# Giving every engine of a fused MoE–SSM–MoE layer a written interleaving plan

**Profile.** How to read it: one execution, slowest core, us unless ns; L and a number is a source line. 1 busy time by engine, 2 the same in 40 slices (tenths; PEclk the granted TensorE clock), 3 DMA queues, 4 the chain that set the end, 5 groups by cost and what they waited for, 6 DMA issues and landing times.

```text
span 1402.2 us, 19047 instructions
## 1 busy us (share of the span) xinstructions
PE 1030.9 (74%) x4256; PEld 596.0 (43%) x4257; DVE 783.5 (56%) x3056; ACT 626.4 (45%) x1369; POOL 585.7 (42%) x602
## 2 busy tenths in 40 slices
PE   5674999781887886887764828768867887699970
PEld 2231555451545544545442324344444454355540
DVE  5943555510274476585577676765765855244425
ACT  3312555342625635636526324365456354255540
POOL 0673144604141043253254462554664264745540
PEclk9857999995898898999985957999989999899995
DMA  9112233331112012112011020121121021344425
GB/s 280 66 57 60 64 84 83 93 86 43 48 40 63 24 34 76 39 46 63 27 31 41 17 73 24 36 62 35 46 68 36 24 66 50 87 121 126 115 81 177
DMA packets 109302, 94.25 MB, mean 67 GB/s; under 512 B 16992, under 2 KB 97504, under 8 KB 108928
## 3 DMA queue, kind: packets, MB, share of 16 engines
q1 hardware_dynamic: 92352, 57.92, 15.5%
q0 software_dynamic: 16832, 35.03, 8.1%
HBM read 48.58 MB, written 48.63 MB: 69 GB/s over the span
## 4 chain that ended last, share of the span: by engine, by line
PE 48%; DVE 21%; ACT 14%; issue 8%; POOL 4%; DMA 3%; SPq 1%; DVEq 0%; ACTq 0%; POOLq 0%
PE bank L615 12%; PE bank L624 9%; PE bank L421 6%; PE bank L900 4%; PE bank L634 3%; POOL rows_by_expert L522 3%; ACT arena L647 3%; DVE arena L433 3%; PE bank L952 2%; ACT arena L728 2%; DVE arena L739 2%; PE bank L940 2%; PE bank L629 2%; PE bank L956 2%; ACT arena L1057 2%
## 5 line engine op out<-in xcount | busy, mean ns | idle before, releaser
L522 POOL DMA_INDIRECT rows_by_expert<-arena x256 | 255.9, 1000 | 229.7 <-DVE arena L515 148.9
L615 PE MATMUL bank<-WUG,arena 128*128 x568 | 315.3, 638 | 29.3 <-DVE arena L671 28.4
L671 DVE TENSOR_TENSOR arena<-arena,bank 128x256 f32<-128x256 f32 x284 | 119.0, 420 | 362.3 <-ACT arena L653 350.7
L624 PEld LDWEIGHTS bank<-WDT,arena 128*128 128x128 f32 x1136 | 164.8, 203 | 343.3 <-issue 343.1
L624 PE MATMUL bank<-WDT,arena 128*128 x1136 | 206.9, 308 | 136.2 <-ACT arena L647 135.6
L647 ACT ACTIVATE arena<-bank 128x512 f32<-128x512 f32 (+2 forms) x294 | 171.6, 584 | 130.4 <-PE bank L634 109.2
L700 POOL DMA_INDIRECT results_by_token<-arena x142 | 140.0, 986 | 162.0 <-ACT arena L647 119.7
L653 ACT ACTIVATE arena<-bank,arena 128x256 f32<-128x256 f32 x284 | 135.0, 476 | 154.2 <-PE bank L615 153.5
L421 PE MATMUL bank<-WAT,arena 128*128 128x512 f32 x256 | 140.9, 649 | 34.1 <-ACT arena L428 32.8
L428 ACT ACTIVATE arena<-bank 128x512 f32<-128x512 f32 x128 | 76.0, 596 | 196.4 <-PE bank L421 190.7
L720 POOL DMA_INDIRECT arena<-results_by_tile,arena x128 | 129.9, 1015 | 70.0 <-issue 36.0
(11 more groups left out here) (198 smaller groups left out, 1373.4 us busy)
## 6 DMA issues: line engine op xcount, KB each, us to landing
arena<-rows_by_expert SPq DMA_DIRECT2D x284, 66.0 KB
results_by_tile<-arena SPq DMA_DIRECT2D x142, 64.0 KB, 1.6
arena<-results_by_token SPq DMA_DIRECT2D x8, 1024.0 KB, 6.1
rows_by_expert<-arena POOLq DMA_INDIRECT x256, 2.3
layer<-arena SPq DMA_DIRECT2D x8, 512.0 KB
out<-arena SPq DMA_DIRECT2D x8, 512.0 KB, 3.5
results_by_token<-arena POOLq DMA_INDIRECT x142, 2.3
rows_by_expert<-no_rows SPq DMA_DIRECT2D x4, 528.0 KB, 7.8
```

What stands on the lines that cost most here:

```text
L522: pool.indirect_dma_start(xg[2 * n + half_of(g)], bass.IndirectOffsetOnAxis(ap=slots[k % 4][:, t, c:c + 1], axis=0), X[:, g * GT + t, :], ...
L615: pe.matmul(B[s % 2][:, :], ev[:, (slot - L_UP) % EV, E_XT], WUG_[:, bass.ds(expert_of(j) * (2 * F), 2 * F)], start=True, stop=True).then_ ...
L624: last = pe.matmul(B[2][:, E_Y], ev[:, (slot - 1) % EV, P + c * P:P + (c + 1) * P], WDT_[:, bass.ds(expert_of(j) * (2 * D) + c * D, D)], s ...
```

**Starting point.**

| | before |
|---|---|
| median of three runs | 1404.38 us |
| profiled execution | 1404.09 us, span 1402.2 us |
| TensorE (PE) busy | 1030.9 us, 74% of the span, mean granted clock 0.87 |
| VectorE (DVE) busy | 783.5 us, 56% |
| ScalarE (ACT) busy | 626.4 us, 45% |
| GpSimd (POOL) busy | 585.7 us, 42% |
| chain that ended last | PE 48%, DVE 21%, ACT 14%, issue 8%, POOL 4%, DMA 3% |

**Task.**

```python
x = x + 0.5 * ffn(layernorm(x))          # 8 experts, best 2 of them per token
x = x + attn(layernorm(x))               # selective scan along each sequence
x = x + 0.5 * ffn(layernorm(x))

# ffn: router, choice, experts
gate_hidden = einsum('nh,erh->ner', x, W_A)            # W_A 8 x 64 x 128
topk_scores, topk_idx = top_k(sqrt(sum(gate_hidden ** 2)), 2)
topk_w = softmax(topk_scores)
y_e = (silu(W_B gate_hidden) * (W_up x)) @ W_down      # 128 -> 256 -> 128
out = sum of the two chosen y_e, weighted by topk_w

# attn: projection 128 -> 644 (z, x_ssm, B, C, dt), then for each token
h = clip(dA * h + x_t B_t, -10, 10);  y_t = C_t h      # 4 heads, 64 x 64 state
y = layernorm((y + x_ssm * Dparam) * silu(z)) @ out_proj, clipped, normalized again
```

**Modification.** The periods, the ticks and the table go. Each engine's program is now the mixer (and the first routes of groups 4 to 7) as a backbone with a call of `fill()` between its steps, and a written plan, one string per engine, that says for every such place which steps of the other streams come there. The letters of TensorE are u (first product of an expert tile), b (its transposes and second product), r (second route), c (bound check); those of the others are alike, with o the output of a group on VectorE and y the indexed stores of expert results on GpSimd, g the gathers. The expert work of one slot is split on TensorE, ScalarE and SyncE into two streams that advance by themselves. The gaps between runs, counted in slots, go from 0, 14, 0 to 7, 7, 7. The output of a group and the row statistics get buffers of their own, the weighing of gathered rows is split in four parts, and some waits are added where the lockstep had kept the order.

```diff
-GAP = [0, 14, 0]
-L_UP, L_HT, L_DN, L_STORE = 2, 4, 5, 7
+GAP = [7, 7, 7]
+L_UP, L_HT, L_DN, L_END = 2, 4, 5, 6
...
-LAST_SLOT = START[3] + RUN_TILES[1] + L_STORE
+LAST_SLOT = START[3] + RUN_TILES[1] + L_END
...
 class Fill:
 
 
-    def __init__(self, step):
-        self.step, self.n = step, 0
-
-    def __call__(self, period, tick):
-        while self.n < slots_at(period, tick):
-            self.step(self.n)
-            self.n += 1
+
+    def __init__(self, plan, **streams):
+        self.places, self.streams = iter("".join(plan.split()).split("|")), streams
+        self.n = {letter: 0 for letter in streams}
+
+    def step(self, letter):
+        function, steps = self.streams[letter]
+        function(self.n[letter])
+        self.n[letter] += 1
+
+    def __call__(self):
+        for letter in next(self.places, ""):
+            self.step(letter)
 
     def rest(self):
-        while self.n < LAST_SLOT:
-            self.step(self.n)
-            self.n += 1
+        for place in self.places:
+            for letter in place:
+                self.step(letter)
+        for letter, (function, steps) in self.streams.items():
+            while self.n[letter] < steps:
+                self.step(letter)
+
+
+PLAN_PE = """
+bbbbuuuuu||||||||u|||||||||bu||||||b||||bubu|bb||b||||u||||bu|ubu||||bubububu|bububububububububububububububububu
+bububububububububububububububububububububububububububububububububububububububububububuuuuuuububbbbbbubububububub
+ububububububububububububububub|bu|b|||buu||||buubu||||bu||||bu|||||bu||bu|||bcubububcubu|bu|bu|||bububub|u|||bru
+bu||||br||||br|||||br||rur|||bruurbubrubrub|cubu||b||brucu|||bubu|burbub||||br||||ru|||||br||rur|||bruurbubrubru
+b|cubu||b||brucu|||bubuuuuuuu|brbrbbb||||r||||r|||||r||rr|||rrrc|||||rc||||r||||r||||r|||||r||rr|||rrrrc|||||rc|
+|||u||||||||rr|||||rr||rr|||brbububrbubrubrucbu|b||b||rucu|||bubu|buubu||||brub||||bru|||||br||bru|||bruurbrburu
+rbu|b|ru|c||buubu|||bububrucbububu|brubu||||br||||br|||||br||rur|||bruurbrburucbuubbububrucbuburburbubrburubrbur
+ubrurrrbububububrububububububububububububububuuuuuuububbbbbbububububububububuubbbububuuububbubbububububububububu
+bububububububububububububububububububububububububububububububububububububububububububububuuuuubbb
+"""
...
             elif half == 0:
                 pe.wait_ge(r["x2_ready"], g + 1)
                 pe.wait_ge(m["exps_ready"], min(g + 2, GROUPS))
+                pe.wait_ge(r["placed"], k)
+                pe.wait_ge(m["checked"], g + 1)
...
+                after(act, e["ug_made"], up_to(slot - EV))
...
+        def route2_dve(ch, n):
+            g, step = divmod(n, 15)
+            if step == 0:
+                route_stats(ch, 1, g)
+            elif step < 9:
+                route_reduce(1, g, step - 1)
+            elif step == 9:
+                route_max(ch, 1, g)
+            elif step == 10:
+                route_choose(ch)
+            elif step == 11:
+                route_onehot(ch, 1, g)
+            elif step == 12:
+                route_scores(ch)
+            elif step == 13:
+                route_place(ch, 1, g)
+            elif g in (CUT - 1, GROUPS - 1):
+                tables(ch, 2 + half_of(g))
+                start_counts(ch)
+
+        def route2_pool(n):
...
-        def mix_act_weigh(g):
+        def mix_act_weigh(n):
+
+            g, part = divmod(n, 4)
             act.wait_ge(arrived[g % 2], (g // 2 + 1) * 16 * GT * K2)
-            for c in range(K2):
-                for t in range(GT):
+            for t in range(2 * part, 2 * part + 2):
+                for c in range(K2):
                     row = G[:, g % 2, t, c, :]
                     last = act.activation(row, row, ACT.Copy, scale=WR[:, g * GT + t, c:c + 1])
             last.then_inc(m["weighed"], 1)
...
         def mix_pe_cum(g):
             pe.wait_ge(m["decay_ready"], g + 1)
+            after(pe, m["checked"], g)
+            if g >= 2:
+                pe.wait_ge(r["placed"], GROUPS + g - 1)
...
+        def outs_dve(ch, n):
+
+            g, step = divmod(n, 4)
+            if step == 0:
+                mix_out(ch, g)
+            elif step == 1:
+                mix_out_stats(ch)
+            elif step == 2:
+                mix_out_norm(ch)
+            else:
+                mix_x2(ch, g)
...
+        def check_dve(ch, n):
+            g, step = divmod(n, 2)
+            if step == 0:
+                mix_k(ch, g)
+            else:
+                mix_bound(ch, g)
...
-            fill = Fill(experts_pe)
+            fill = Fill(PLAN_PE, u=(experts_pe_up, LAST_SLOT), b=(experts_pe_batch, LAST_SLOT), r=(route2_pe, 11 * GROUPS), c=(check_pe, 2 * GROUPS))
...
             route_pe_rank(0, GROUPS - 1)
-            for g in range(GROUPS + 1):
-                p = MIX0 + g
-                now_, last_ = g < GROUPS, g > 0
-                fill(p, 4)
-                if now_:
-                    mix_pe_T(g, 0)
-                    mix_pe_T(g, 1)
-                    fill(p, 5)
-                    mix_pe_dt(g, 0)
-                    mix_pe_dt(g, 1)
-                    fill(p, 6)
-                    mix_pe_bcT(g)
-                    fill(p, 8)
-                    mix_pe_project(g, 0)
-                    mix_pe_project(g, 1)
-                    mix_pe_cum(g)
-                    fill(p, 9)
-                    mix_pe_cb(g)
-                if last_:
-                    fill(p, 10)
-                    route_pe_T(1, g - 1, 0)
-                    fill(p, 11)
-                    route_pe_T(1, g - 1, 1)
+            for g in range(GROUPS):
+                for half in range(2):
+                    fill()
+                    mix_pe_T(g, half)
+                for half in range(2):
+                    fill()
+                    mix_pe_dt(g, half)
+                fill()
+                mix_pe_bcT(g)
+                for n in range(2):
+                    fill()
+                    mix_pe_project(g, n)
+                fill()
+                mix_pe_cb(g)
+                fill()
+                mix_pe_cum(g)
                 for t in range(CHUNKS):
-                    fill(p, 12 + 2 * t)
-                    if now_:
-                        if t < CHUNKS - 1:
-                            mix_pe_project(g, 2 * t + 2)
-                            mix_pe_project(g, 2 * t + 3)
-                        mix_pe_state(g, t)
-                        mix_pe_y(g, t)
-                    if last_:
-                        route_pe_gate(1, g - 1, 2 * t)
-                        fill(p, 13 + 2 * t)
-                        route_pe_gate(1, g - 1, 2 * t + 1)
-                fill(p, 20)
-                if now_:
-                    mix_pe_yT(g, 0)
-                    fill(p, 21)
-                    mix_pe_yT(g, 1)
-                    mix_pe_bound(g)
-                    fill(p, 24)
-                    mix_pe_out(g, 0)
-                fill(p, 25)
-                if last_:
-                    route_pe_rank(1, g - 1)
-                if now_:
-                    fill(p, 26)
-                    mix_pe_out(g, 1)
-                    mix_pe_last(g)
+                    if t < CHUNKS - 1:
+                        fill()
+                        mix_pe_project(g, 2 * t + 2)
+                        fill()
+                        mix_pe_project(g, 2 * t + 3)
+                    fill()
+                    mix_pe_state(g, t)
+                    fill()
+                    mix_pe_y(g, t)
+                for half in range(2):
+                    fill()
+                    mix_pe_yT(g, half)
+                for half in range(2):
+                    fill()
+                    mix_pe_out(g, half)
             fill.rest()
...
+            fill = Fill(PLAN_DVE, e=(experts_dve, LAST_SLOT), r=(lambda n: route2_dve(ch, n), 15 * GROUPS), c=(lambda n: check_dve(ch, n), 2 * GROUPS),
+                        o=(lambda n: outs_dve(ch, n), 4 * GROUPS))
...
+            fill = Fill(PLAN_POOL, y=(experts_pool, LAST_SLOT), r=(route2_pool, GROUPS * GT * K2), g=(gather, GROUPS * GT * K2))
```

More of the change, by code:

```diff
@@ L129, in batches, with up_to @@
     return BATCHES[slot]
+def up_to(slot):
+    return sum(max(0, min(slot - START[r] + 1, RUN_TILES[r % 2])) for r in range(4))
 class Fill:
-    def __init__(self, step):
-        self.step, self.n = step, 0
-    def __call__(self, period, tick):
-        while self.n < slots_at(period, tick):
-            self.step(self.n)
-            self.n += 1
-    def rest(self):
-        while self.n < LAST_SLOT:
-            self.step(self.n)
-            self.n += 1
+    def __init__(self, plan, **streams):
[8 more added lines that the diff above has]
+            self.step(letter)
+    def rest(self):
+        for place in self.places:
[4 more added lines that the diff above has]
+                self.step(letter)
@@ L437, in route_stats, with route_max @@
                 v.wait_ge(loaded_x[g // 2], 16)
-            row_stats(ch, [X[:, g * GT + t, 0:D] for t in range(GT)], mv_r)
```

(144 more changed lines are left out.)

338 lines of the change are left out of this document (100 added, 238 removed).

**Effect.** Run time went down by 14.2%.

The changed kernel takes 1206.7 us (median of four runs, 1202.39 to 1207.3) against 1405.33 us of the kernel before: a ratio of 0.8575, 95% interval 0.8544 to 0.8605. The profiled execution has a span of 1204.2 us, 198.0 us less than before.

What follows compares the result with a forecast made beforehand. The prediction took the lockstep to set the mixer's pace, TensorE being busiest overall. It summed 1404 + 20 + 50 - 176 = 1298 us, a little less for the hole's wait for stored results: 1290 us, range 1220 to 1355.

Steps and rivals of the forecast that it cites:

- the lockstep: Middle of the kernel: said to set the pace, 97 us per mixer group, with no engine full there.
- The 75 us per group: Mixer: with steps freed from the lockstep, a group was estimated at 75 us where it was 97.
- 176 us saved over eight: Mixer: eight groups, each 22 us shorter, were to save 176 us.
- the 15 us that it put on top: Mixer: the estimate was 75 us per group, with VectorE's work per group near 60 us.
- 42 fewer expert slots: Mixer: the eight groups were to lose some 42 expert slots, 106 us of TensorE's work.
- the moved tiles priced as added time: Outside the mixer: 22 slots moved ahead were to add about 20 us, 20 moved behind 50 us.
- one 80 us window: Hole between first experts and mixer: TensorE busy 45 us of 80, 35 us idle for moved tiles to fill.
- The way to slower: Mixer: in-order engines stand at expert or route steps, groups stay at 97 us, about 1465 us; chance of slower 0.07.

**Why the prediction was wrong in size.**

**The cause.** The gain is the order of the steps in the engines' in-order streams, and it needs the new places of the expert steps and those of output, route and check together, with gathers that fit them. The changed code with the order of the kernel before took 1418.7 us, with the new plans 1206.7 us: 212 us. With only the expert steps (and the gathers and the weighing) in their new places it took 1342.3 us, 76 us less than with the old order; with only output, route and check (and the gathers and the weighing) 1353.8 us, 65 us less. That makes 141 us with the gathers counted in both, and the other 71 us come only when both are there. (The gaps between runs went with the experts' places.) What the gathers and the weighing bring alone wasn't run; with output, route and check in new places and all else in the old order, moving them too made the difference between 1457.7 and 1353.8 us. The place where it shows is VectorE in the mixer: in the old order it stood without work for 295.9 us of 792.5 us, with one half 241.8 us or 231.1 us, with both 113.6 us of 587.4 us.

**How it works.** An engine that stands at a step whose input isn't there holds everything behind it. In the run with output, route and check in new places and experts and gathers in the old, VectorE stood 36.6 us at one addition; reductions of the route stood behind it, their input was written by 809.3 us, and they ran from 842.6 us on. The Trainium skill (TensorE: Matmul & The Clock Gate, section "Architectural detail: the array is 16× 32×32, not 1× 128×128") calls the queues of ScalarE and VectorE strictly first in, first out. This trace agrees.

In the old order the same table put an expert slot on all engines at once, so VectorE came to the multiply before ScalarE had the SiLU (119.9 us of waiting in the mixer), and came to the mixer's own steps with nothing put ahead of them. The new plan lets an expert multiply come later than the product that it belongs to (20.0 us of waiting), and puts pieces of the last group's route and output where VectorE would wait for the mixer. One wait taken away alone is mostly given back at the next step: with only the multiplies one slot later, 83 us of waiting for the SiLU went from the mixer, VectorE's idle time there fell by 19 us, and the kernel gained 19 us.

**What set the pace of the mixer.** The prediction had TensorE as the busiest engine and the lockstep as what sets the pace between the first experts and the end. That held: with the same work in another order the groups lie 72 us apart where they were 97, VectorE is busy for 81% of the mixer (473.8 of 587.4 us) where it was 64%, and TensorE for 86% where it was 75%. Which of the two bounds the mixer now isn't shown: VectorE's idle time there fell by 167 us and TensorE's by 110 us (192.2 to 82.2 us). The Trainium skill (Perfetto Trace Analysis, "Identifying the Most-Contended Engine") says that the matmuls' busy share is no good measure of how close TensorE is to its limit, that the share of its weight loads is one (beside the share of its peak rate that is used), and that for VectorE the busy share is a fair one. By the weight loads VectorE would be the fuller of the two in the mixer, with 64% against 44% before and 81% against 51% after; no run here tests it.

**The 75 us per group were right, two of the reasons not.** The forecast was 75 us for a group, 176 us saved over eight; it is 72 us, and the mixer is 190 us shorter. Of VectorE's work the forecast was right (near 60 us a group; 59 us measured), but the 15 us that it put on top were not worked out from anything, so that the sum hit is partly luck. The forecast also counted on 42 fewer expert slots between the mixer's steps. It was 18 tiles, and the old kernel with the same split of its tiles (89 ahead, 92 within, 104 behind) took 1411.3 us, no gain at all. And it said that the plan newly lets a group's mixer start while the output and route of the group before are under way. The old lockstep did that too, in the same period; what is new is where in the period they stand.

**The step that failed: the moved tiles priced as added time.** The sum put 20 us ahead of the mixer and 50 us behind it. Measured were 27 us less ahead and 19 us more behind, so 78 us of the 92 us by which the sum missed (it saved 106 us, and the span fell by 198 us) lie here; the mixer has the other 14. Two things were wrong. First, letters of the plan were counted, among them those of the gaps between runs, seven slots on either side, which hold no tile: 10 more tiles came ahead, not 22, and 7 more behind, not 20. (The rest of the difference isn't worked out.) At 2.53 us the 7 tiles make 18 us, near the 19 us measured behind. Second, the idle time that the tiles ahead could fill was read from one 80 us window (35 us, of which 6 us lie in the mixer already), while TensorE was idle 68.6 us of the 248.2 us between 100 us and the mixer's start. The new plan, which runs the experts there in one block, leaves 19.6 us of 221.2 us idle, at a granted clock of 0.96 where it was 0.87: TensorE's busy time grew by 22 us with the 10 tiles, and its idle time fell by 49 us. That is the order too. The old kernel with the same 10 tiles more ahead took 6 us longer there, and with the experts alone in their new places that stretch took 223 us.

**The way to slower** (an engine that stands at an expert or route step holds the mixer, the groups stay at 97 us, and the time is 1465 us, though its own terms, 1404 + 20 + 50, make 1474) didn't come with the new plans, which fit the chip. It came in one mixed order: output, route and check in new places with experts, gathers and weighing in the old took 1457.7 us, with the groups some 103 us apart. There GpSimd, not waiting but busy with the stores of a route, kept a group's gathers back, and the mixer stood for 36.6 us. The mechanism is real, and with the gathers moved too it was gone (1353.8 us).

**What to carry to other kernels.**

When several in-order engines run interleaved streams, look for the waits of the engine with the most small steps, stretch by stretch, and ask what else could stand ahead of each; moving one kind of step alone gives little, because the engine only arrives earlier at the next missing input. Don't judge such a change one half at a time: here the halves brought 76 and 65 us and the whole 212 us, and one inconsistent mix lost 39 us. When you read waits by stretch, look at where the longest one lies: a wait that ends at the edge of a stretch belongs to the one before. When you price moved work, count what really runs (tiles, not slots) and sum the idle time over the whole stretch that it moves into, not over its worst window.

**What the runs showed of the hardware.**

TensorE's busy time fell by 36 us (1030.9 to 994.6 us) for the same products, along with a mean granted clock that went from 0.87 to 0.91. A good half of that, 20 us, is the products of the expert tiles (719 to 699 us); the router's (L421 before, L458 after) didn't get faster (140.9 to 142.8 us). Between 300 and 400 us the changed kernel's TensorE was busy for 92.6 us and granted 1.00, the upper of its two levels (2.4 GHz) throughout. Between 600 and 700 us, where no expert tile runs, it was busy for 70.6 us and granted 0.78 in the mean, between the two levels (1.2 and 2.4 GHz). GpSimd took about 1.0 us for each indexed store or gather of 128 rows, in the kernel before (1000 and 1015 ns) as after (1002 and 980 ns); at that pace a group's 16 gathers, taken in turn with a route's stores, held up the mixer for the 36.6 us told above. The window rows of the kernel after:

```profile
300.00:400.00 100.00, 92.59 (x467) 58.02 (x467) 58.42 (x191) 72.97 (x176) 50.72 (x53) 1.00 0.33 84
...
600.00:700.00 100.00, 70.58 (x256) 39.29 (x257) 83.49 (x332) 56.22 (x148) 74.71 (x77) 0.78 0.19 55
```
